# Moving the first image pair's embedding and the large constant tiles into the setup of a graph, attention and expert kernel

**Profiler page.** One profiled execution on the slowest core, in us unless ns is written; L12 is line 12 of the kernel. 1 busy time (PEld: TensorE's weight loads), 2 busy tenths in 40 slices (PEclk: granted clock), 3 DMA queues, 4 the chain that ended last, 5 costly groups with the idle time before them and its releaser, 6 DMA issues.

```text
span 5129.8 us, 81306 instructions
## 1 busy us (share of the span) xinstructions
PE 4804.8 (94%) x29710; PEld 3194.6 (62%) x29710; DVE 3517.5 (69%) x7660; ACT 2991.8 (58%) x6161; POOL 1268.7 (25%) x1169
## 2 busy tenths in 40 slices
PE   5389999999999999999999999999999999999998
PEld 4256666666666666666666666666666666666654
DVE  3167677777777776777776777777677777767774
ACT  0036666656666665666665665666566666666665
POOL 1113122222222222222221222222222222222121
PEclk8689999999999999999999999999999999999998
DMA  1332333343333243334333333324323332332220
GB/s 38 102 89 73 84 80 72 77 88 80 77 85 70 75 86 82 79 77 85 72 79 77 79 79 86 73 74 86 82 79 78 86 73 77 86 82 70 39 46 6
DMA packets 193397, 386.00 MB, mean 75 GB/s; under 512 B 74986, under 2 KB 118634, under 8 KB 193002
## 3 DMA queue, kind: packets, MB, share of 16 engines
q1 hardware_dynamic: 191978, 379.91, 33.2%
q10 hardware_dynamic: 1024, 0.89, 0.1%
HBM read 309.13 MB, written 109.26 MB: 82 GB/s over the span
## 4 chain that ended last, share of the span: by engine, by line
PE 55%; issue 22%; POOL 10%; DVE 6%; ACT 3%; DMA 2%; SPq 0%; POOLq 0%; ACTq 0%; DVEq 0%; another core or an unknown queue 0%
PE ps L1142 9%; PE ps L1121 8%; PE ps L1130 8%; PE ps L1178 8%; PE ps L1196 5%; PE ps L1169 4%; DVE neg_max_halves L894 3%; PE ps L1239 3%; POOL tokens L746 3%; POOL moe_T L741 2%; ACT probs L778 2%; PE ps L1260 2%; DMA image_rows<-image_by_row 2%; PE ps L1154 2%; POOL nodes_T L723 1%
## 5 line engine op out<-in xcount | busy, mean ns | idle before, releaser
L894 DVE TENSOR_REDUCE neg_max_halves<-ps 123x1 f32<-123x432 f32 (+1 forms) x3584 | 2016.6, 597 | 596.4 <-PE ps L1142 586.8
L778 ACT ACTIVATE probs<-ps 123x432 f32<-123x432 f32 x3584 | 1684.3, 541 | 602.2 <-PE ps L1121 579.8
L1142 PE MATMUL ps<-k_stack,q_stack 96*123 96x432 f32 x3584 | 1299.9, 396 | 37.3 <-DMA k_stack<-qk_scratch 22.3
L1121 PE MATMUL ps<-q_stack,k_stack 97*123 97x432 f32 x3584 | 1247.0, 394 | 64.5 <-DVE neg_max_halves L894 22.1
L1142 PEld LDWEIGHTS ps<-k_stack,q_stack 96*123 96x123 f32 x3584 | 644.1, 188 | 432.4 <-issue 289.5
L1121 PEld LDWEIGHTS ps<-q_stack,k_stack 97*123 97x123 f32 x3584 | 642.8, 186 | 360.2 <-issue 96.6
L1130 PE MATMUL ps<-probs,v_and_one 123*32 123x432 f32 x7168 | 787.7, 553 | 13.8 <-ACT probs L778 13.8
L841 ACT ACTIVATE hidden<-ps,plain_w 128x432 f32<-128x432 f32 x640 | 400.5, 634 | 182.0 <-PE ps L1196 181.9
L1178 PE MATMUL ps<-adjacency,parts_hi 112*128 112x392 f32 x1344 | 467.0, 347 | 5.3 <-DVE parts_lo L916 4.1
L1178 PE MATMUL ps<-adjacency,parts_lo 112*128 112x392 f32 x1344 | 461.7, 344 | 0.0
L711 POOL COPY patch_columns<-image_rows 96x392 f32<-96x392 f32 x256 | 238.3, 959 | 822.5 <-PE ps L1154 736.0
(11 more groups left out here) (156 smaller groups left out, 6197.9 us busy)
## 6 DMA issues: line engine op xcount, KB each, us to landing
image_rows<-image_by_row SPq DMA_DIRECT2D x256, 586.9 KB
q_stack<-qk_scratch SPq DMA_DIRECT2D x256, 216.0 KB, 8.2
k_stack<-qk_scratch SPq DMA_DIRECT2D x256, 216.0 KB, 9.3
image_by_row<-in_x SPq DMA_DIRECT2D x192, 196.0 KB
qk_scratch<-parts_hi SPq DMA_DIRECT2D x64, 432.0 KB, 2.5
qk_scratch<-parts_lo SPq DMA_DIRECT2D x64, 432.0 KB, 3.2
out<-tokens SPq DMA_DIRECT2D x64, 215.2 KB
tokens_next<-in_txt SPq DMA_DIRECT2D x64, 19.2 KB
```

Of the source, the lines that this page charges most:

```text
L778: act.activation(P[:, (g * 2 * NB + unit) % SLOTS, h, :], T[0:BLK, 0:HW], ACT.Exp, scale=SCALE).then_inc(free[r], 1)
L894: v.tensor_reduce(NM[:, qb * HEADS + h, half:half + 1], T[0:BLK, 0:keys], AX.X, ALU.max, negate=True).then_inc(free[r], 1)
L1121: mm = pe.matmul(T[0:BLK, 0:cn], KS[:, g % 2, h, kb * BLK:(kb + 1) * BLK], QS[:, g % 2, h, c0:c0 + cn], start=True, stop=True)
L1142: mm = pe.matmul(T[0:BLK, 0:cn], QS[0:SHIFT_ROW, g % 2, h, qb * BLK:(qb + 1) * BLK], KS[0:SHIFT_ROW, g % 2, h, c0:c0 + cn], start=True, st ...
```

**Starting point.**

| what | value |
|---|---|
| median of three runs | 5137.61 us |
| the profiled execution's own time | 5131.56 us |
| its span in the profile | 5129.8 us |
| TensorE (PE) busy | 4804.8 us, 94% |
| VectorE (DVE) busy | 3517.5 us, 69% |
| ScalarE (ACT) busy | 2991.8 us, 58% |
| GpSimd (POOL) busy | 1268.7 us, 25% |
| PE busy tenths, first six of 40 slices of 128 us | 5, 3, 8, 9, 9, 9 |
| granted TensorE clock, tenths, the same slices | 8, 6, 8, 9, 9, 9 |

**Reference program.**

```python
p = x.reshape(B, 3, 28, 8, 28, 8).transpose(0, 2, 4, 1, 3, 5).reshape(B, 784, 192)
h = p @ W_embed + b_embed + sin_positional_encoding(784, 64)
deg = zeros(784).at[dst].add(1.0) + 1.0
dinv = deg ** -0.5
for i in range(3):
    hw = h @ W_gcn[i]
    agg = hw / deg
    agg = agg.at[:, dst].add(hw[:, src] * dinv[src] * dinv[dst])
    h = relu(agg + b_gcn[i])
h = concatenate([h @ W_out + b_out, txt], axis=1)
h = h + attention(layernorm(h))
h = h + experts(layernorm(h))      # shared expert + top 2 of 4, gated
```

**Modification.** Part of the first pairs' preparation and of the filling of constant tiles moves out of the body into the setup block. In the setup, SyncE issues the row sort of pair 0 right after the two loads that the one-hot rows need, loads the four quarters of pair 0, and issues the row sort of pair 1. GpSimd fills the large constant tiles and packs the quarters, TensorE embeds them after the edge-count groups 8, 10, 12 and 13, and VectorE adds the positions. TensorE begins the first six count groups in the same loop as the degrees, one chunk of one-hot rows at a time, where it waited for all of them before. The body's first window leaves those steps out. The tiles that the setup now writes are allocated before its temporary ones.

```diff
 def windows(pairs):
-    out = [(0, window(-9, 0, pairs))]
+    done = [("fetch", 0), ("fetch", 1)] + [(kind, 0, q) for kind in ("load", "xc", "embed") for q in range(4)]
+    out = [(0, [st for st in window(-9, 0, pairs) if st not in done])]
...
+        def fetch_rows(eng, image, slot, b, semaphore):
+            for c in range(CH):
+                dst = fetched[slot, b, c * PATCH:(c + 1) * PATCH, :]
+                eng.dma_start(dst.rearrange("q (i w) -> q i w", i=GRID),
+                              x[image, c, :, :].rearrange("o (i q) w -> (o q) i w", q=PATCH)).then_inc(semaphore, 16)
+
+        def load_quarter(eng, slot, b, quarter, semaphore):
+            rows = fetched[slot, b, :, quarter * QROW:(quarter + 1) * QROW]
+            src = bass.AP(rows.tensor, rows.offset,
+                          [[1, SHIFTS], [GRID * GRID * PATCH, CH * PATCH], [1, QROW - SHIFTS + 1]])
+            eng.dma_start(xm[b][0:SHIFTS * CH * PATCH, 0:QROW - SHIFTS + 1], src).then_inc(semaphore, 16)
+
+        def pack_quarter(pool, b):
+            src = X[b].rearrange("p i (j g s) -> p g i j s", g=2, s=SHIFTS)[:, :, :, :, 0]
+            return pool.tensor_copy(XCB[:, b, :, :].rearrange("p g (i j) -> p g i j", j=GRID), src)
+
+        def embed_quarter(pe, T):
+            for g in range(2):
+                for b in range(2):
+                    mm = pe.matmul(T[64 * b:64 * b + 64, 0:QPATCH], EMB[:, g, :], XCB[:, b, g, :],
+                                   start=g == 0, stop=g == 1, tile_position=(0, 64 * b))
+            return mm
...
                 def _(sp):
+                    for b in range(2):
+                        fetch_rows(sp, slice(b, b + 1), 0, b, sorted_sem[0])
                     sp.dma_start(W[:, :], plain[:, EMB_W:PLAIN_W]).then_inc(load_sem, 16)
...
+                    sp.wait_ge(sorted_sem[0], FETCHES)
+                    for quarter in range(4):
+                        if quarter:
+                            sp.wait_ge(packed_sem, 2 * quarter)
+                        for b in range(2):
+                            load_quarter(sp, 0, b, quarter, quarter_sem)
+                        if quarter == 0:
+                            for b in range(2):
+                                fetch_rows(sp, slice(2 + b, 3 + b), 1, b, sorted_sem[1])
+                    sp.wait_ge(sorted_sem[1], FETCHES)
...
                 def _(pool):
+                    def pack(quarter):
+                        pool.wait_ge(quarter_sem, X_LOADS * (quarter + 1))
+                        if quarter:
+                            pool.wait_ge(emb_full, quarter)
+                        for b in range(2):
+                            pack_quarter(pool, b).then_inc(packed_sem, 1)
+                        pool.wait_ge(packed_sem, 2 * quarter + 2)
+
+                    settle(pool.memset(halfneg[:, :], -0.5))
+                    settle(pool.memset(MR[:, TOKENS:COLS].bitcast(F32), 0.0))
+                    settle(pool.memset(QS[64:SHIFT_ROW, :, :, :].bitcast(F32), 0.0))
+                    pack(0)
+                    settle(pool.memset(KS[64:SHIFT_ROW, :, :, :].bitcast(F32), 0.0))
+                    settle(pool.memset(KS[SHIFT_ROW:SHIFT_ROW + 1, :, :, :].bitcast(F32), 1.0))
+                    for quarter in range(1, 4):
+                        pack(quarter)
...
                 def _(v):
+                    for quarter in range(4):
+                        c = slice(quarter * QPATCH, (quarter + 1) * QPATCH)
+                        v.wait_ge(emb_full, quarter + 1)
+                        v.tensor_tensor(HE[:, c], ps[:, 6 + quarter % 2, 0:QPATCH], posb[:, c], ALU.add
+                                        ).then_inc(emb_free, 1)
...
                 def _(pe):
-                    pe.wait_ge(hot_sem, 2 * NEC)
+                    def counts(n, c, start, stop):
+                        half, sblk = n // NG, n % NG
+                        return pe.matmul(ps[0:GBLK, n % 6, 0:GHALF], hot_s[:, c, sblk * GBLK:(sblk + 1) * GBLK],
+                                         hot_d[:, c, half * GHALF:(half + 1) * GHALF], start=start, stop=stop)
...
+                    def embed(quarter):
+                        pe.wait_ge(packed_sem, 2 * quarter + 2)
+                        if quarter < 2:
+                            pe.wait_ge(root_sem, 1)
+                        else:
+                            pe.wait_ge(emb_free, quarter - 1)
+                        embed_quarter(pe, ps[:, 6 + quarter % 2, :]).then_inc(emb_full, 1)
+
                     pe.wait_ge(init_p, 2)
                     for c in range(NEC):
+                        pe.wait_ge(hot_sem, 2 * c + 2)
                         for half in range(2):
                             mm = pe.matmul(ps[:, 6 + half, 0:GHALF], ones[:, :],
                                            hot_d[:, c, half * GHALF:(half + 1) * GHALF],
                                            start=c == 0, stop=c == NEC - 1)
-                    mm.then_inc(deg_full, 1)
+                        if c == NEC - 1:
+                            mm.then_inc(deg_full, 1)
+                        for n in range(6):
+                            counts(n, c, c == 0, False)
                     pe.wait_ge(init_v, 2)
-                    for n in range(2 * NG):
...
+                    for n in range(6):
+                        loops(n, False, True).then_inc(cnt_full, 1)
+                    pe.wait_ge(load_sem, LOADS)
+                    for n in range(6, 2 * NG):
+                        pe.wait_ge(cnt_free, n - 5)
+                        loops(n, True, False)
                         for c in range(NEC):
-                            mm = pe.matmul(ps[0:GBLK, n % 6, 0:GHALF], hot_s[:, c, sblk * GBLK:(sblk + 1) * GBLK],
-                                           hot_d[:, c, half * GHALF:(half + 1) * GHALF],
-                                           start=False, stop=c == NEC - 1)
+                            mm = counts(n, c, False, c == NEC - 1)
                         mm.then_inc(cnt_full, 1)
+                        if n in (8, 10, 12, 13):
+                            embed((8, 10, 12, 13).index(n))
...
-        INIT = 11
+        INIT = 6
...
                 if init:
-                    settle(pool.memset(halfneg[:, :], -0.5))
                     settle(pool.memset(OBT[64:65, :, :], 1.0))
                     settle(pool.memset(OT2[:, :], 0.0))
-                    for tile in (XS["a"], XS["m"], MR):
+                    for tile in (XS["a"], XS["m"]):
                         settle(pool.memset(tile[:, TOKENS:COLS].bitcast(F32), 0.0))
                     settle(pool.memset(VV[:, :, :, :, :], 0.0))
                     settle(pool.memset(VV[:, :, :, :, HD:HD + 1], 1.0))
-                    settle(pool.memset(QS[64:SHIFT_ROW, :, :, :].bitcast(F32), 0.0))
-                    settle(pool.memset(KS[64:SHIFT_ROW, :, :, :].bitcast(F32), 0.0))
-                    settle(pool.memset(KS[SHIFT_ROW:SHIFT_ROW + 1, :, :, :].bitcast(F32), 1.0))
```

More of the change, by code:

```diff
@@ L331, in row @@
             return RW[0:BLK, a + i * n:a + (i + 1) * n]
+        X = [t[0:96, :].rearrange("p (i w) -> p i w", i=QROWS) for t in xm]
+        MR = xm[0][96:96 + HEADS, 0:COLS].bitcast(F32R)
+        XCB = sb("patch_columns", [96, 2, 2, QPATCH], F32)
+        HE = sb("embedded_T", [128, PATCHES], F32)
+        halfneg = sb("minus_half", [BLK, NB], F32)
+        QS = sb("q_stack", [SHIFT_ROW + 1, 2, HEADS, COLS], F32R)
+        KS = sb("k_stack", [SHIFT_ROW + 1, 2, HEADS, COLS], F32R)
+        fetched = nc.dram_tensor("image_by_row", (2, 2, CH * PATCH, GRID * GRID * PATCH), F32, kind="Internal").ap()
+        def fetch_rows(eng, image, slot, b, semaphore):
[17 more added lines that the diff above has]
+            return mm
         bo0, bo1 = ROWS["bo"]
         load_sem = sem("setup_load")
+        LOADS = 96 + 16 * SHIFTS
         const_sem = sem("setup_iota")
@@ L338, in build @@
         init_p = sem("setup_pool")
+        set_p = sem("setup_pool_chain")
         hot_sem = sem("setup_onehot")
@@ L343, in build @@
         root_sem = sem("setup_root")
+        sorted_sem = [sem(f"setup_rows_sorted_{p}") for p in range(2)]
+        quarter_sem = sem("setup_quarter_loaded")
+        packed_sem = sem("setup_quarter_packed")
+        emb_full = sem("setup_embed_full")
+        emb_free = sem("setup_embed_free")
         with ExitStack() as tmp:
@@ L378, in _, with settle @@
                     pool.memset(slide[:, :], 0.0).then_inc(init_p, 1)
+                    made = [0]
+                    def settle(ins):
+                        made[0] += 1
+                        ins.then_inc(set_p, 1)
+                        pool.wait_ge(set_p, made[0])
+                    def pack(quarter):
[13 more added lines that the diff above has]
+                        pack(quarter)
                 @block.vector
@@ L396, in _ @@
                                         ALU.is_equal).then_inc(hot_sem, 1)
-                    v.wait_ge(load_sem, 96 + 16 * SHIFTS)
```

(51 more changed lines are left out.)

**Forecast.** TensorE, 94% busy, binds most of the kernel, but counting and a serial load-pack ring bind the start. The body comes 83 us forward, about 3 us are given back: 5137.6 - 80 = 5058 us, between 5044 and 5076 us.

**Effect.** Change in run time: -1.4%.

The changed kernel took 5060.98 us (median of four runs, 5056.01 to 5066.99) where the kernel before took 5139.2 us beside it: 78.2 us less, a ratio of 0.9855 with a 95% interval of 0.9841 to 0.987, which is 67 to 82 us. The forecast was 5058 us. The profiled execution of the changed kernel took 5066.99 us, the longest of its four, and that of the kernel before 5131.56 us, so the two spans stand only 64.6 us apart.

What follows compares the result with a forecast made beforehand.

Steps and rivals of the forecast that it cites:

- the start binds: At the start TensorE is mostly idle: counting until 99.04 us, then pair 0's serial quarters, pair 1's load only at 175.64 us.
- the ring: Serial load and pack of the first pair's four quarters, 16.11 us per pack; in the new setup packs at 56, 72, 88 us.
- early counting: In the setup, six groups counted as one-hot chunks arrive, done at about 41 us; three more groups and first embed by 56 us.
- the large fills run free while GpSimd waits: In the setup, the large fills, 5.85 us each, run while GpSimd waited, with no cost counted for them.
- the main term of its sum: Body begins with pair 1's load at about 93 us instead of 175.64, which moves it forward by 83 us.
- about 3 us are given back at the begin of the body: At the body's begin, some 3.5 us of small fills still stand before the first graph product; about 3 us lost.
- the rest moves as a whole: What follows the start of the body should shift as a whole, its order unchanged.
- the forecast of 80 us: Whole kernel: the predicted gain, 83 us forward less about 3 us given back, from 5137.6 to 5058 us.
- The slower side: Body: new query and key tile places slow 7,168 score matmuls by 20 ns, 143 us back, 5200 us; slower had chance 0.02.

**Why the prediction was right, and where it was off.**

The main cause of the gain is that the first pair's four quarters are loaded, packed and embedded beside the edge counting instead of after it. With the quarters of pair 0 and the row sorts of pairs 0 and 1 put back into the body, and all else of the change kept, the kernel took 5114.8 us where the kernel before took 5123.62 us on that chip. The first layer norm of the expert part (the first expert norm) serves as a fixed point of the traces: the change brings it forward by 69.4 us, from 388.45 to 319.04 us, and with pair 0 back in the body it comes at 378.16 us, so that 59.1 of them are lost.

- **That the start binds, and that the ring, in which a load waits for the pack before it and a pack for the embed before it, goes on from the first embed: right.** The forecast took 16.11 us from one pack to the next, the shortest of the three steps of the kernel before; the setup of the changed kernel has 16.48 and 16.18 us. The body begins about 4 us after the last pack, as forecast (101.94 and 105.96 us).
- **That early counting counts only through the ring: right.** The first embed stands behind the ninth count group. With the counting put back behind all one-hot rows the first embed came at 82.45 instead of 68.22 us and the body at 119.80 instead of 105.96 us; that kernel took 5072.03 us against 5123.62 us for the one before.
- **That the large fills run free while GpSimd waits: wrong.** This is the step that failed. The forecast put the cost of GpSimd's fills beside the setup at nothing, the first embed's end at 56 us and the begin of the body at 93 us; measured were 69 and 105.96 us. So the main term of its sum, 83 us by which the body comes forward, was 69.7 us. The fills take GpSimd's time, which nobody needed, but they also hold up VectorE: the cast of the edges took 4.24 us instead of 0.19 us, and three later casts, up to 0.29 us each before, took 4.7 to 5.6 us. So the degree add, the root behind it and the first count eviction came some 12 us late, and with them the seventh count group, which needs the place of the first. With the same fills moved behind the second and third pack, the seventh group began at 41.88 instead of 53.98 us and the body at 91.84 us; with the fills written by ScalarE the body began at 91.85 us, and the kernel took 5043.36 us against 5058.11 us for the changed one on the same chip. Both times of the body are within 2 us of the 93 us that were forecast. The Trainium skill, "SBUF — State Buffer", section "Who interferes with whom", says that VectorE and GpSimd share a pair of ports, held by one of them for a whole instruction, that copies, casts and operations of a tensor and a scalar can need it, and that ScalarE waits for no one. The trace agrees: 4.24 us for the cast beside GpSimd's fill, 0.19 us beside ScalarE's.
- **That about 3 us are given back at the begin of the body: right at the first graph product, not behind it, and small.** The first graph product does come late, 5.8 us after the load for pair 1 instead of 3.2 us, but at the first expert norm 69.4 of 69.7 us are left. The work for the first pair waits at this point for GpSimd to pack the second pair's first quarter, which ended at 122.03 us.
- **That the rest moves as a whole: shown up to 319 us, and open in size for the rest.** By the traces the forecast of 80 us should have been 69. The medians fell by 78.2 and, on a second chip, 80.3 us, some 9 to 12 us more than the first expert norm moved. Single executions of either kernel differ by 9 to 14 us, and two traces of the changed kernel differ by 11.4 us from that norm to the end (4746.2 and 4734.8 us; the kernel before took 4741.4 us). On a third chip it went the other way: with the large fills back in the body the norm came 70.3 us earlier than in the one trace of the kernel before, but the median fell by only 61.2 us, and three other kernels gained 1.5 to 4.5 us less than their norm moved. All these kernels have the new places of the tiles, so these are not shown to make the body faster. The surplus seems to go with the chip on which the kernels were timed, and its cause stays open. The forecast of 5058 us hit 5060.98 us in part by luck: a gain at the start overstated by 11 us met 9 us that no run ties to the change.
- **The slower side, that the new places of the query and key tiles slow the score matmuls: not seen.** Their means are 397 and 394 ns in the changed kernel, where they were 396 and 394 ns.

**What to carry to other kernels.**

When a chain of transfers and an independent computation stand one behind the other at the start of a kernel, put them side by side and then ask which of the two sets the new end: here it was the ring of load, pack and embed, and beside that, what brought its second pack forward (early counting, an undisturbed VectorE) was worth about 13 us each at the first expert norm. Work that is moved onto an idle GpSimd is not free while VectorE is on the path: look at what VectorE does in that stretch, and put large fills where it idles too, or on ScalarE. Check a shift at a fixed point early in the trace, where two traces of the changed kernel agreed to 1.4 us, before reading it from medians of executions that spread by ten.

**What the runs showed of the hardware.**

- A fill by GpSimd (5.85 us, for 32 x 6912 fp32 as for 1 x 6912) stops a VectorE cast of even 128 x 4 elements until it ends (4.73 us instead of 0.17 us; one of 12 x 256 elements took 5.62 us instead of 0.29 us), and also the one-hot operation of a tensor and a scalar (6.25 us instead of 0.62 us where a fill had just started, with pair 0 back in the body). The same fill written by ScalarE left the cast of the edges at 0.19 us.
- It does not stop every VectorE operation: the subtraction of two tiles, 128 x 836, took 1.03 us beside the key fill, and 1.03 us without any fill in the kernel before. The same section of the Trainium skill's page "SBUF — State Buffer" says that an operation with two inputs contends with GpSimd instructions that read, not with those that only write; the trace agrees for this pair.
- It goes the other way too: in the changed kernel the two copies of the first pack on GpSimd, 1.71 us together for the second pack, took 7.74 us while VectorE issued one-hot rows back to back, and those kept their step of 0.54 us. The first copy alone took 6.90 us, and both were done at 36.31 us, after VectorE's row of one-hot operations had ended at 34.46 us:

```profile
28.57 7.74 POOL L359 COPY patch_columns<-image_rows 96x392 f32<-96x392 f32 x2 [20.09 <-DMA image_rows<-image_by_row]
...
33.84 0.62 DVE L471 TENSOR_SCALAR onehot_dst<-iota,edges_f 126x784 bf16<-126x784 f32 x1
```
